# One scan over both batch rows in three of four channel chunks of a selective-scan kernel

### Which function is being tuned?

```python
delta = jax.nn.softplus(xc @ xd_w @ dtp_w + dtp_b)
Bm = xc @ xB_w
Cm = xc @ xC_w
A = -jnp.exp(A_log)
dA = jnp.exp(delta[..., None] * A)
dBx = (delta * xc)[..., None] * Bm[:, :, None, :]
# scan over tokens, with h = 0 ahead of the first
h = dA_t * h + dBx_t
y = jnp.einsum('bdn,bn->bd', h, C_t)
...
y = y * jax.nn.silu(z) @ out_w + res        # y holds D * xc as well
```

### Which lines change?

In chunk 0 a state is scanned as before, in two operations of 256 tokens. In chunks 1, 2 and 3 one operation scans all 512 columns, the second row right behind the first. Two things make that equal to two scans. The step size of the second row's token 1 is overwritten with 1e20, so that its decay is exp(1e20*A) = 0 and nothing passes from the first row to the second. And since the first token no longer enters as an initial value, token 1 of each row is given in full: B at token 1 is overwritten by decay*B0*u0 + B1*u1, for all 16 states and both rows, and u at token 1 by 1. The decays for it (`gain`) come from two small ACT operations per chunk, the rest from small POOL operations. `bu` then holds 2x256 values instead of 2x257. The PSUM buffers of the scanned states are now taken in turn by DVE's own states only (`h_slot`), and both halves of a POOL state's scan run ahead of the preceding multiplication by C.

```diff
+            def reset_delta(g, jj, c):
+                pool.wait_ge(gain_ready, job_count(g, jj, CI - 1, c))
+                pool.wait_ge(u_ready, job_count(g, jj, CI, c + 1))
+                pool.tensor_tensor(delta[:, c, 1, 1:2], reset_root[:, :], reset_root[:, :], ALU.mult).then_inc(delta_reset, 1)
+            def at_token(t):
+                return b_all[:, :, :, :, t].rearrange("p n i b -> p b (n i)")
+            def joint_part_0(g, jj, c):
+                if c == 1:
+                    pool.tensor_copy(b_keep[:, :, :], at_token(1))
+                pool.tensor_tensor(carried[:, :, :], gain[:, c, :, :], at_token(0), ALU.mult).then_inc(joint_parts, 1)
+            def joint_part_1(g, jj, c):
+                u = [u_buf[:, c % 2, :, t].unsqueeze(2).to_broadcast([P, NB, NST]) for t in (0, 1)]
...
+                pool.tensor_tensor(carried[:, :, :], carried[:, :, :], u[0], ALU.mult)
+                pool.tensor_tensor(added[:, :, :], b_keep[:, :, :], u[1], ALU.mult).then_inc(joint_sums, 1)
+            def set_joint(g, jj, c):
+                pool.wait_ge(joint_sums, job_count(g, jj, CI - 1, c))
+                pool.wait_ge(b_done, job_count(g, jj, STATES, NST * c))
+                pool.tensor_tensor(at_token(1), carried[:, :, :], added[:, :, :], ALU.add)
+                pool.memset(u_buf[:, c % 2, :, 1:2], 1.0).then_inc(joints_set, 1)
...
             def b_times_u(g, jj, s):
+                if n == 0 and c > 0:
+                    pool.wait_ge(joints_set, job_count(g, jj, CI - 1, c))
...
+                if c > 0:
+                    pool.tensor_tensor(bu[:, s % NBU, 0:NB * L].rearrange("p (b t) -> p b t", b=NB),
+                                       b_all[:, n // NU, n % NU, :, 1:], u_buf[:, c % 2, :, 1:], ALU.mult).then_inc(b_done, 1)
+                    return
...
             def period(g, jj, first, last):
                 for s in range(STATES):
+                    if s % NST == NST - 1 and s < 3 * NST:
+                        joint_part_1(g, jj, s // NST + 1)
                     b_times_u(g, jj, s)
+                    if s % NST == NST - 1 and s < 3 * NST:
+                        set_joint(g, jj, s // NST + 1)
+                    if s % NST == NST - 2 and s < 3 * NST:
+                        joint_part_0(g, jj, s // NST + 1)
...
+                    if s % NST == 12 and s < 3 * NST:
+                        reset_delta(g, jj, s // NST + 1)
...
+            def joint_gain(g, jj, c):
...
+                for b in range(NB):
+                    last = func(gain[:, c, b, :], neg_a[:, k, c, :], ACT.Exp, scale=delta[:, c, b, 1:2])
+                last.then_inc(gain_ready, 1)
...
+            def h_slot(s):
+                return len([v for v in range(s) if v not in POOL_C]) % NU
             def scan(g, jj, s, b):
...
-                h = h_ps[:, s % NU, :] if inside else ch[:, s % NPR, :]
+                h = h_ps[:, h_slot(s), :] if inside else ch[:, s % NPR, :]
+                if s >= NST:
+                    dve.tensor_tensor_scan(h, decay[:, s % NDP, :], bu[:, s % NBU, 0:NB * L], 0.0, ALU.mult, ALU.add
+                                           ).then_inc(scan_done, 1)
+                    return
                 cols = slice(b * L, (b + 1) * L)
-                last = dve.tensor_tensor_scan(h[:, cols], decay[:, s % NDP, cols], bu[:, s % NBU, b, 1:],
-                                              bu[:, s % NBU, b, 0:1], ALU.mult, ALU.add)
+                last = dve.tensor_tensor_scan(h[:, cols], decay[:, s % NDP, cols], bu[:, s % NBU, b * S + 1:(b + 1) * S],
+                                              bu[:, s % NBU, b * S:b * S + 1], ALU.mult, ALU.add)
```

More of the change, by code:

```diff
@@ L31 @@
 LN_SLACK = 2.0 ** -23
+RESET_ROOT = 1e10
+LEAST_A = 1e-17
 def mamba_phase(nc, a, h_mid, bc_dram):
@@ L206, in mamba_phase @@
         u_buf = sb("u_buf", [P, 2, NB, S])
-        bu = sb("bu", [P, NBU, NB, S])
+        bu = sb("bu", [P, NBU, T])
         ch = sb("ch", [P, NPR, NB * L])
@@ L215, in mamba_phase @@
         y_t = sb("y_t", [P, 4, P])
+        reset_root = sb("reset_root", [P, 1])
+        b_keep = sb("b_keep", [P, NB, NST])
+        gain = sb("gain", [P, CI, NB, NST])
+        carried = sb("carried", [P, NB, NST])
+        added = sb("added", [P, NB, NST])
         y_ps = ctx.enter_context(nc.psum_tensor("y_ps", [P, 4, P], F32))
@@ L255, in mamba_phase @@
         first_steps = sem("first_steps")
+        neg_a_ready = sem("neg_a_ready")
+        gain_ready = sem("gain_ready")
+        delta_reset = sem("delta_reset")
+        joint_parts = sem("joint_parts")
+        joint_sums = sem("joint_sums")
+        joints_set = sem("joints_set")
         gates_ready = sem("gates_ready")
@@ L411, in _ @@
             pool.memset(sq_bias[:, :], -0.75 * 3 ** -0.5).then_inc(zeros_set, 1)
+            pool.memset(reset_root[:, :], RESET_ROOT).then_inc(zeros_set, 1)
             pool.memset(ident[:, :], 0.0).then_inc(ident_set, 1)
@@ L456, in delta_x @@
                 pool.tensor_tensor(u_buf[:, c % 2, :, :], delta[:, c, :, :], xc[:, jj % 2, c, :, :], ALU.mult).then_inc(u_ready, 1)
+            def reset_delta(g, jj, c):
[10 more added lines that the diff above has]
+                u = [u_buf[:, c % 2, :, t].unsqueeze(2).to_broadcast([P, NB, NST]) for t in (0, 1)]
+                pool.wait_ge(u_ready, job_count(g, jj, CI, c + 1))
+                pool.wait_ge(joint_parts, job_count(g, jj, CI - 1, c))
+                pool.tensor_tensor(carried[:, :, :], carried[:, :, :], u[0], ALU.mult)
[5 more added lines that the diff above has]
+                pool.memset(u_buf[:, c % 2, :, 1:2], 1.0).then_inc(joints_set, 1)
             def b_times_u(g, jj, s):
                 c, n = s // NST, s % NST
+                if n == 0 and c > 0:
+                    pool.wait_ge(joints_set, job_count(g, jj, CI - 1, c))
                 if c == 0 and n % NU == 0:
@@ L469, in b_times_u @@
                     pool.wait_ge(scan_done, job_count(g, jj, STATES, s + 1 - NBU))
-                pool.tensor_tensor(bu[:, s % NBU, :, :].rearrange("p b s -> p (b s)"),
+                if c > 0:
+                    pool.tensor_tensor(bu[:, s % NBU, 0:NB * L].rearrange("p (b t) -> p b t", b=NB),
+                                       b_all[:, n // NU, n % NU, :, 1:], u_buf[:, c % 2, :, 1:], ALU.mult).then_inc(b_done, 1)
+                    return
+                pool.tensor_tensor(bu[:, s % NBU, :],
                                    b_all[:, n // NU, n % NU, :, :].rearrange("p b s -> p (b s)"),
@@ L501, in lead_in @@
                 pool.wait_ge(ident_set, 2)
+                pool.wait_ge(zeros_set, 6)
                 for c in range(CI):
@@ L689, in decays @@
                 k = BLOCK_OF_JOB[jj % 4]
-                if n == 0:
+                if n == 0 and c == 0:
                     act.wait_ge(delta_ready, job_count(g, jj, CI, c + 1))
+                elif n == 0:
+                    act.wait_ge(delta_reset, job_count(g, jj, CI - 1, c))
                 if positive(job_count(g, jj, STATES, s + 1 - NDP)):
@@ L699, in lead_in @@
                 act.wait_ge(consts_loaded, 16 * n_const_dmas)
-                act.wait_ge(zeros_set, 5)
+                act.wait_ge(zeros_set, 6)
                 act.wait_ge(ident_set, 2)
@@ L706, in lead_in @@
                 act.sem_inc(read_of("first", 0, 0), 1)
-                func(neg_a[:, :, :, :], neg_a[:, :, :, :], ACT.Identity, scale=-1.0).then_inc(setup_act, 1)
                 for f in range(4):
@@ L722, in lead_in @@
                 softplus_powers(0, 0, 2)
-                act.wait_ge(setup_act, 7)
+                act.wait_ge(setup_act, 6)
+                act.wait_ge(neg_a_ready, 1)
                 for s in range(NDP):
@@ L740, in prepare_back @@
                 projections(g, jj)
+            def joint_gain(g, jj, c):
+                k = BLOCK_OF_JOB[jj % 4]
+                act.wait_ge(delta_ready, job_count(g, jj, CI, c + 1))
+                for b in range(NB):
+                    last = func(gain[:, c, b, :], neg_a[:, k, c, :], ACT.Exp, scale=delta[:, c, b, 1:2])
+                last.then_inc(gain_ready, 1)
             def after_even(g, jj, u, first, last):
@@ L747, in after_even @@
                     softplus_log(g, jj, 2)
+                if u in (3, 6, 7):
+                    joint_gain(g, jj, {3: 1, 6: 2, 7: 3}[u])
                 if u in (4, 5) and not first:
@@ L874, in scan @@
                     dve.wait_ge(b_done, job_count(g, jj, STATES, s + 1))
-                    if inside and positive(c_count(g, jj, s - NU)):
-                        dve.wait_ge(c_done, c_count(g, jj, s - NU))
+                    if inside and positive(c_count(g, jj, s) - NU):
+                        dve.wait_ge(c_done, c_count(g, jj, s) - NU)
                     if not inside and positive(job_count(g, jj, STATES, s + 1 - NPR)):
                         dve.wait_ge(y_added, job_count(g, jj, STATES, s + 1 - NPR))
-                h = h_ps[:, s % NU, :] if inside else ch[:, s % NPR, :]
```

(28 more changed lines are left out.)

### What does the profiler show before the change?

How to read it: one execution, slowest core, us unless ns; L and a number is a source line. 1 busy time by engine, 2 the same in 40 slices (tenths; PEclk the granted TensorE clock), 3 DMA queues, 4 the chain that set the end, 5 groups by cost and what they waited for, 6 DMA issues and landing times. The chain is left out here.

```text
span 10626.7 us, 153432 instructions
## 1 busy us (share of the span) xinstructions
PE 8447.0 (79%) x42776; PEld 6923.8 (65%) x42776; DVE 8624.7 (81%) x13553; ACT 5870.0 (55%) x8819; POOL 7310.6 (69%) x7270
## 2 busy tenths in 40 slices
PE   6877777777777787777787778777778776999998
PEld 5666666666666666666666666666666664777776
DVE  5998999998999999999999999999999995333332
ACT  4555555555555555555555555555555553444443
POOL 5888888888888888888888888888888884000000
PEclk8888888888888888888888888888888886999999
DMA  2221222222222222212222222222222121000000
GB/s 87 86 71 66 77 86 80 86 80 85 81 80 80 79 86 78 73 67 83 80 86 80 86 80 86 80 81 79 86 80 75 68 78 48 11 8 12 12 8 10
DMA packets 366118, 730.25 MB, mean 69 GB/s; under 512 B 143671, under 2 KB 188891, under 8 KB 365275
## 3 DMA queue, kind: packets, MB, share of 16 engines
q1 hardware_dynamic: 361560, 717.54, 19.3%
q10 hardware_dynamic: 3714, 2.89, 0.1%
HBM read 699.27 MB, written 21.05 MB: 68 GB/s over the span
## 5 line engine op out<-in xcount | busy, mean ns | idle before, releaser
L470 POOL TENSOR_TENSOR bu<-b_all,u_buf 128x514 f32<-128x514 f32 x4096 | 4877.6, 1216 | 167.7 <-DVE h_ps L883 111.6
L883 DVE TENSOR_TENSOR_SCAN h_ps<-decay,bu 128x256 f32<-128x256 f32 x6144 | 4180.0, 736 | 474.1 <-ACT decay L695 286.4
L695 ACT ACTIVATE decay<-delta,neg_a 128x512 f32<-128x512 f32 x4096 | 2808.6, 689 | 3035.2 <-DVE h_ps L883 2159.8
L1129 PE MATMUL y_ps<-ident,ch 128*128 128x128 f32 x16384 | 2628.2, 312 | 766.0 <-DVE ch L899 424.9
L1129 PEld LDWEIGHTS y_ps<-ident,ch 128*128 128x128 f32 x16384 | 2232.9, 162 | 1191.7 <-DVE ch L899 573.3
L479 POOL TENSOR_TENSOR ch<-ch,c_all 128x512 f32<-128x512 f32 x1024 | 1353.4, 1322 | 1241.1 <-DVE ch L883 1240.3
L899 DVE TENSOR_TENSOR ch<-h_ps,c_all 128x512 f32<-128x512 f32 x3072 | 1975.9, 670 | 0.0
L883 DVE TENSOR_TENSOR_SCAN ch<-decay,bu 128x256 f32<-128x256 f32 x2048 | 1503.8, 734 | 22.8 <-PE y_ps L1129 19.9
L1014 PE MATMUL w_ps<-xn,in_w 128*128 128x257 f32 x4096 | 1101.4, 414 | 202.7 <-ACT xn L586 89.6
L1014 PEld LDWEIGHTS w_ps<-xn,in_w 128*128 128x128 f32 x4096 | 809.8, 209 | 368.3 <-issue 87.1
L1472 POOL TENSOR_TENSOR rstd_F<-h_F 128x514 f32<-128x514 f32 x16 | 17.5, 1094 | 1434.9 <-DMA h_F<-h_mid 1434.9
(11 more groups left out here) (247 smaller groups left out, 10807.7 us busy)
## 6 DMA issues: line engine op xcount, KB each, us to landing
b_all<-bc_dram SPq DMA_DIRECT2D x512, 514.0 KB, 8.0
c_all<-bc_dram SPq DMA_DIRECT2D x512, 514.0 KB, 9.0
in_w<-in_L_attn_in_w SPq DMA_DIRECT2D x64, 1024.0 KB, 5.0
x_in<-in_x SPq DMA_DIRECT2D x128, 256.0 KB, 2.6
out_w<-in_L_attn_out_w SPq DMA_DIRECT2D x64, 512.0 KB, 3.9
h_mid<-h_cur SPq DMA_DIRECT2D x32, 257.0 KB, 2.2
h_F<-h_mid SPq DMA_DIRECT2D x16, 514.0 KB, 3.8
out<-o_sb SPq DMA_DIRECT2D x64, 86.0 KB
```

The source lines that it names most:

```text
L470: pool.tensor_tensor(bu[:, s % NBU, :, :].rearrange("p b s -> p (b s)"), b_all[:, n // NU, n % NU, :, :].rearrange("p b s -> p (b s)"), u_ ...
L695: func(decay[:, s % NDP, :].rearrange("p (b t) -> p b t", b=NB), delta[:, c, :, 1:S], ACT.Exp, scale=neg_a[:, k, c, n:n + 1]).then_inc(dec ...
L883: last = dve.tensor_tensor_scan(h[:, cols], decay[:, s % NDP, cols], bu[:, s % NBU, b, 1:], bu[:, s % NBU, b, 0:1], ALU.mult, ALU.add)
L1129: last = pe.matmul(y_ps[:, k, :], ch[:, s % NPR, k * P:(k + 1) * P], ident[:, :], is_transpose=True, start=False, stop=(n == NST - 1 and k ...
```

### What were the times without the change?

| | before |
|---|---|
| median of 3 executions (lowest to highest) | 10635.43 us (10620.58 to 10636.7) |
| profiled execution, own time | 10628.51 us |
| profiled execution, span | 10626.7 us |
| PE busy (matmuls) | 8447.0 us (79%) |
| DVE busy | 8624.7 us (81%) |
| POOL busy | 7310.6 us (69%) |
| ACT busy | 5870.0 us (55%) |
| mean granted TensorE clock | 0.86 |

### What happened to the run time?

Faster: a run takes 1.8% less time than it did.

The kernel after takes 10435.72 us (median of 4 runs, 10431.63 to 10442.91) against 10636.07 us before (10620.58 to 10637.4): a ratio of 0.9817, 95% interval 0.9804 to 0.9829 (estimated over all runs of both, so it differs a little from the quotient of the medians). That is 200 us less. In the two profiled executions, 195 us apart, 185 us of it lie in the 64 jobs, 2.9 us in each, and 9 us in the second phase, which the change doesn't touch.

A forecast was written before the change was run, and what follows sets the result against it. DVE's 126.7 us of work in a 137.8 us job set the pace. Saving 0.12 us in 48 states gives 5.8 us a job, of which 3.7 us, 235 us in all, was counted on: 10400 us, range 10240 to 10570.

The forecast's parts named there:

- DVE's saving: First phase: dropping one of two scan operations in 48 states saves 5.8 us of DVE a job, 370 us in 64 jobs.
- DVE sets the pace: First phase: DVE, 92% busy with 126.7 us of a 137.8 us job, is the bound; POOL has some 24 us slack.
- Only the fixed part goes: Scans of 48 states a job: columns stay the same, so merging saves one operation's fixed part, taken as 0.12 us.
- POOL's added work: POOL in a job: small operations and a dearer product raise its work from 113.9 to about 121 us.
- The 19 small operations a job: POOL: about 19 small operations a job, 0.27 us each with strided reads, add some 5 us.
- The dearer product of B and u: POOL: skipping each row's first token costs half the gap of 1323 to 1216 ns; 48 products add 2.5 us.
- Part of the gain turns into waits between DVE and POOL: First phase: DVE and POOL both near 121 us a job, so waits leave 3.7 of 5.8 us saved.
- POOL's work lies off the path but for that: First phase: POOL's work may rise to about 121 us a job, costing only through waits between it and DVE.
- The prediction's way to slower: POOL reaches 126.6 us a job, needs 139 us with some 12 us of stalls: about 10710 us; slower given 11%.

### Why was the prediction right, and where its steps were not?

The prediction said 10400 us, 235 us faster, in a range of 10240 to 10570; measured were 10435.72 us, 200 us faster. Direction and size held, but two of its steps missed and partly made up for each other: DVE's saving was put at 5.8 us a job and was 7.7, the part lost in waits was put at 2.1 us and was 4.9. That the total came within 36 us is in part luck.

**The main cause.** The gain is not mainly that 96 scan operations a job became 48. It is that they no longer read an initial value from memory. When the kernel before was given just a constant 0.0 as the initial value in chunks 1 to 3 (which leaves the first token's part out there), with two operations a state and nothing else changed, it took 10462.09 us, a ratio of 0.9839. When the kernel after was given two scans a state with the constant, it took 10483.33 us (0.9873), and with the same two scans starting from a column in memory 10683.17 us (1.0040). The operand is worth 1.6 points one way and 1.7 the other; the merging alone is worth 0.56 points (0.9873 to 0.9817). By duration, a scan of 256 columns took 737 ns with the operand from memory and 680 ns without, and in a row of them 0.64 against 0.58 us each.

**DVE sets the pace.** The prediction read 126.7 us of DVE in a job of 137.8 us as the bound. That held in the main. DVE stayed the busiest engine of the phase; with 126 us of its work a job took 137.7 to 138.6 us, and with 118 to 121 us it took 132.4 to 135.7. It is not the only bound. The kernel after without its small POOL operations and the kernel after with Identity for Silu have DVE's work within 0.4 us a job of each other, and their jobs are 2.1 us apart.

**"Only the fixed part goes", 0.12 us a state.** This step missed. The columns, it argued, stay, so the gain is the fixed part of one operation. The fixed part is small. Two scans of 512 columns took 2.34 us and four of 256 with a constant start 2.43, so 0.045 us a state goes by merging. The other 0.115 us a state is the operand of two scans, which the prediction never priced although the diff replaces it by 0.0. Together they are 0.16 us a state, over 48 states the 7.7 us of DVE work a job that were measured, where the prediction had 5.8. The 0.12 us that it took, a choice below the 186 ns of a small reduction, was almost three times what merging saves.

The page "ScalarE: Activation LUTs" of the Trainium skill, section "What ACT_TABLE_LOAD costs", says of an ACT operation that each operand of one value a partition read from memory adds about 93 ns. The scans here show the same kind of cost on DVE, with 57 ns. The same section puts a table load at about 1283 ns, and the trace agrees (1283 ns).

**POOL's added work.** The 19 small operations a job were put at 5 us; in the trace after they sum to 239 us in 52 jobs, 4.6 us a job. That held. The dearer product of B and u did not come. It was put at half of the 107 ns between that product and the one with C, 2.5 us a job; with rows of 256 columns and a gap it took 1194 ns against 1216 before. POOL came to 116.7 us a job, not 121.

**Part of the gain turns into waits between DVE and POOL.** A loss was rightly expected, but it was 4.9 us a job, not 2.1, and it stood elsewhere. DVE's waits for POOL's product hardly grew (2.3 to 2.4 us a job by the trace). The waits for ACT's decays grew by 2.8 us, from 4.5 to 7.3, and those for operands of its other operations by 1.8, mostly PE's transposed output. The largest single wait stands ahead of state 52, where a Silu pass and two table loads keep ACT from the decays; it was there before, at 2.89 us, and is 3.35 now. So only 0.5 us of the growth stands there. The rest is spread over other states, the largest parts 0.7 us ahead of state 51 and 0.5 ahead of state 22. With two decay buffers DVE can only use up two states ahead of such a block, and it now does so sooner. That the blocks cause the loss was argued from the trace and not shown. The run meant to take the Silu block away brought other table loads in and did not show it.

**POOL's work lies off the path but for that.** The prediction let POOL's work rise to the 121 us of DVE's and charged it only through waits between the two, 2.1 us a job. Leaving the small operations out, with the scans of 512 columns kept, took 10285.01 us, 151 us less than the kernel after (by the ratios to the kernels before measured beside them, some 139). So 4.6 us of small POOL work cost 2.5 us a job, more than the whole charge. About 1.8 of these lie in states 44 to 51, just behind eight convolution weights that POOL makes for the next job; there, as the timeline shows it at one place, POOL's late products hold up PE, then ACT's convolution output, then a decay. The prediction's way to slower, POOL as the new limit throughout, did not occur. POOL's lateness tells mainly at one place.

**What stays open.** Between the kernel before with the constant start (0.9839) and the kernel after with two scans (0.9873) lie the small operations, the narrower product, the new order and the buffers taken in turn. Together they cost 0.3 points (the two intervals just touch), less than the 1.3 points that the small operations cost with merged scans. Either order and buffers gain some of it back, or the small operations cost less while the scans are slower; this was not tried apart. ACT's six small exponentials a job (292 ns each) were in all runs of the kernel after, so that they cost nothing was not shown either. Nor were the 9 us that the second phase took less traced to a cause; they are no part of the mechanism above.

### What carries over to other kernels?

List every operand that a diff changes on the engine that sets the pace, also a scalar one, and look for a row that prices it, before giving the gain to the number of operations. When the pacing engine becomes faster, expect a good part of it back in waits (here 4.9 of 7.7 us, and 3.7 of 6.3 with the constant alone), and look for their places in the timeline state by state. An engine with a busy share of 86% can still be the limit in one stretch of the job, so small work added just there is paid for, and the same work elsewhere may not be.

### What did the runs show of the hardware?

- A DVE scan over 256 fp32 columns that writes to PSUM takes 680 ns with a constant initial value and 737 ns with one read from memory, whether that is the first column of its own input or a column of another tensor. The same scans that write to `ch` in SBUF take 668 and 734 ns. In a row, each further scan adds 0.58 us against 0.64 to 0.65.
- A scan of 512 columns takes 1222 ns, so a column costs 2.1 ns (1222 - 680 over 256 columns). Rate and fixed cost are told apart only by two sizes with the same operands.
- DVE operations of one shape on tensors in SBUF differ in the same kernel: 1267 ns and 891 ns for the two groups of the softplus product after the change, 1687 and 1140 before. The page "SBUF — State Buffer" of the Trainium skill, section "SBUF: two separate sides", says that a DVE operation with two SBUF inputs and a GpSimd operation that reads SBUF lock each other out for a whole operation. That would fit here, but no run took POOL's work away from these operations, so it is not shown.
- An ACT table load takes 1283 ns. With Identity in place of Silu and the preload by hand gone, 10.5 of them came into a job where there had been 4, and the kernel's time changed by no more than 0.2%. The two parts of that edit were not taken apart.
